# Four normalisations written as one subtraction and one product over four tiles

**Trace summary.** One profiled execution on the slowest core, in us unless ns is written; L12 is line 12 of the kernel. 1 busy time (PEld: TensorE's weight loads), 2 busy tenths in 40 slices (PEclk: granted clock), 3 DMA queues, 4 the chain that ended last, 5 costly groups with the idle time before them and its releaser, 6 DMA issues. The chain is left out here.

```text
span 1018.1 us, 30565 instructions; the slowest of 8 cores (1008.7 to 1018.1 us)
## 1 busy us (share of the span) xinstructions
PE 922.0 (91%) x10129; PEld 602.3 (59%) x10129; DVE 804.1 (79%) x3344; ACT 748.0 (73%) x1526; POOL 635.8 (62%) x1102
## 2 busy tenths in 40 slices
PE   5867998988999999998899899998899999989998
PEld 2545776776746566565566566656556666444444
DVE  5448899999898899788889998988878987575532
ACT  1434676866697897886888788987789789866664
POOL 2697866666685567656747567666467755476432
PEclk9869999999799999999999999999999999999999
DMA  8100000000012101111100111111021101113122
GB/s 178 23 1 10 6 11 6 10 6 7 6 51 57 45 10 42 34 42 42 42 26 23 45 38 42 42 47 42 19 61 38 33 26 55 33 42 105 57 70 64
DMA packets 30855, 39.14 MB, mean 38 GB/s; under 512 B 7336, under 2 KB 30082, under 8 KB 30436
## 3 DMA queue, kind: packets, MB, share of 16 engines
q1 hardware_dynamic: 30700, 37.19, 13.6%
HBM read 33.49 MB, written 3.69 MB: 37 GB/s over the span
## 5 line engine op out<-in xcount | busy, mean ns | idle before, releaser
L1818 ACT ACTIVATE ht<-ps,packed 128x392 f32<-128x392 f32 x512 | 274.0, 588 | 43.8 <-PE ps L1100 25.3
L1110 PE MATMUL ps<-ht,we 128*64 128x392 f32 x1024 | 196.1, 508 | 4.3 <-DVE yg L1465 1.4
L1100 PE MATMUL ps<-xs,we_hi 128*128 128x392 f16 x512 | 170.3, 333 | 8.3 <-DVE yg L1465 3.3
L1100 PE MATMUL ps<-xs,we_lo 128*128 128x392 f16 x512 | 168.5, 329 | 0.0
L1566 POOL TENSOR_TENSOR sc<-sc,mx 113x392 f32<-113x392 f32 x128 | 109.3, 861 | 56.3 <-DVE mx L1286 55.7
L1465 DVE SCALAR_TENSOR_TENSOR yg<-ps,packed,gb 128x392 f32<-128x392 f32 x128 | 77.5, 617 | 54.9 <-DMA gb<-gates 27.8
L1110 PEld LDWEIGHTS ps<-ht,we 128*64 128x64 f32 x1024 | 63.7, 136 | 82.0 <-issue 65.0
L1655 ACT ACT_TABLE_LOAD x72 | 92.4, 1283 | 12.7 <-DMA packed<-in_wts 7.4
L1538 POOL TENSOR_TENSOR rs<-ve,cs 98x4 f32<-98x4 f32 x96 | 98.5, 1027 | 5.2
L1100 PEld LDWEIGHTS ps<-xs,we_hi 128*128 128x128 f16 x512 | 51.3, 100 | 77.0 <-issue 27.3
L1532 POOL TENSOR_TENSOR ve<-mv,cs 98x4 f32<-98x4 f32 x96 | 22.0, 232 | 116.6 <-DVE mv L1239 116.4
(11 more groups left out here) (205 smaller groups left out, 2272.6 us busy)
## 6 DMA issues: line engine op xcount, KB each, us to landing
gb<-gates SPq DMA_DIRECT2D x128, 196.0 KB, 3.7
out_y<-yo SPq DMA_DIRECT2D x32, 98.0 KB
xg<-in_x SPq DMA_DIRECT2D x29, 98.0 KB
bias<-in_rel SPq DMA_DIRECT2D x1, 1200.5 KB, 13.4
bias<-in_w SPq DMA_DIRECT2D x2, 512.0 KB
packed<-in_wts SPq DMA_DIRECT2D x1, 871.5 KB, 6.2
gb<-in_amask SPq DMA_DIRECT2D x2, 300.1 KB
we<-in_w SPq DMA_DIRECT2D x1, 512.0 KB
```

Source lines behind the costliest of these rows:

```text
L1100: last = pe.matmul(bank(f"in{b}", g)[:, 0:GTOK], we1[half][:, 128 * b:128 * (b + 1)], xs[:, g.j % 2, :], start=(half == 0), stop=(half == 1))
L1110: last = pe.matmul(bank(f"out{p}", g)[C * e:C * (e + 1), 0:GTOK], we2[:, b, :], ht[:, b % 8, :], start=(h == 0), stop=(h == 1), skip_group ...
L1818: act.activation(ht[:, b % 8, :], bank(f"in{b}", g)[:, 0:GTOK], ACT.Gelu, bias=be1[:, b:b + 1], scale=1.0 / WSCALE).then_inc(S["h_ready"], 1)
```

**Starting point.**

- median of 3 runs: 1025.2 us (1021.57 to 1025.56)
- profiled execution, time: 1019.95 us
- profiled execution, span of its slowest core: 1018.1 us
- spans of all cores: 1008.7 to 1018.1 us
- TensorE, busy: 922.0 us (91%)
- VectorE, busy: 804.1 us (79%)
- ScalarE, busy: 748.0 us (73%)
- GpSimd, busy: 635.8 us (62%)
- mean granted TensorE clock, slowest core: 0.969

**Computes.**

```python
def _ln(x, w, b, eps=1e-05):
    m = jnp.mean(x, axis=-1, keepdims=True)
    v = jnp.mean((x - m) ** 2, axis=-1, keepdims=True)
    return (x - m) * jax.lax.rsqrt(v + eps) * w + b
y = _ln(x, ln1_w, ln1_b)                      # "1": before the window attention
... # q, k, v of 7x7 windows, softmax with bias and mask, projection
x = x + out
z = _ln(x, ln2_w, ln2_b)                      # "2": before the MLP
h = jax.nn.gelu(z @ fc1_w.T + fc1_b, approximate=False)
h = _ln(h, ln3_w, ln3_b)                      # "3": over 256 channels, not touched
x = x + (h @ fc2_w.T + fc2_b)
t = _to_tokens(x)
t = t + _L1_attn_ref(_ln_t(t), ...)           # "u": before the linear attention
t = t + _L1_ffn_ref(_ln_t(t), ...)            # "x": inside and before the experts
```

**Patch.** Each of the four normalisations becomes one subtraction over the four tiles, with the mean broadcast along the channels, into a new tile `xc`, and one product over the four tiles, with the reciprocal deviation broadcast. The subtractions of 1, 2 and u run on GpSimd (`xc1`, `xc2`, `xcu`), that of x on VectorE (`xc`); all four products run on VectorE. The two small operations of the lessened mean (`mm1`) are gone; ScalarE's copy adds the one instead. The low half of the split of `z` (`zl`) moves from GpSimd to VectorE. The waits follow, as the diff shows.

All hours of the timetable are new, and with them the order of the steps on each engine and the choice of the PSUM banks. The products that nobody reads go from 285 to 161 and stand in other places.

```diff
 FRONT = dict(
-    dve="""sua suc su2 su3 wcen eb st1 mv1 z keA ve ...
+    dve="""sua suc su2 su3 wcen eb st1 mv1 z zl keA ve ...
-    pool="""w1lo bi0 bi1 r1 pw1 mm1 zl keB sub0 sub1 sub2 sub3 r2 pw2 x1b r3 pw3 ru pwu tu""",
+    pool="""w1lo bi0 bi1 r1 pw1 xc1 keB sub0 sub1 sub2 sub3 r2 xc2 pw2 x1b r3 pw3 ru xcu pwu tu""",
 BACK = dict(
-    dve="""t2 stx mvx xn xl lg0 lg1 lg2 top tw oh yg0 yg1 yg2 yg3 fin""",
+    dve="""t2 stx mvx xc xn xl lg0 lg1 lg2 top tw oh yg0 yg1 yg2 yg3 fin""",
...
 AWAKE = """
-    G: 0x9 2x11
     comb: 31x17
-    fc10: 0x5 5x6 7x5 9x10
-    fc2: 5x8 10x7
-    hT1: 4x13
-    k: 1x9 6x5
-    kv: 2x9
-    oT: 1x4 5x4 8x5
-    onT: 1x11 3x13 8x8
-    pT0: 3x5 4x6 31x5
-    proj: 1x5 8x10 9x9
-    q: 0x17 2x9
-    s01: 5x7
-    uT: 2x11
-    z2T: 0x9 8x9
-    zT: 0x14 3x4 4x6
+    fc2: 9x7
+    hT0: 0x11
+    kv: 5x5
+    oT: 1x4 2x4
+    onT: 4x11 8x4 18x10
+    pT0: 2x17
+    proj: 1x5 8x8 9x4 18x5
+    q: 1x9 8x5
+    s01: 1x13
+    uT: 1x8
+    zT: 3x14
 """
...
-        less = sb("less", [TOK, 2, 2, GT])
+        xc = {L: sb(f"xc{L}", [TOK, GT, C]) for L in "12ux"}
...
             def mean_variance(g, L):
-                now(dve, {"1": "mean_1", "2": "z2_ready", "3": "vareps_3", "u": "u_ready", "x": "xn_ready"}[L], g, -2)
+                now(dve, {"1": "vareps_1", "2": "vareps_2", "3": "vareps_3", "u": "vareps_u", "x": "x_v3"}[L], g, -2)
+                if L in "12ux":
+                    now(dve, f"centred_{L}", g, -2)
...
-            def normalize(g, L, dst, tiles, signal):
-                now(dve, f"rstd_{L}", g)
-                for t in range(GT):
-                    last = dve.tensor_scalar(dst[:, t, 0:C], tiles(t), mv[L][:, g.j % 2, t, 0:1], rs[L][:, g.j % 2, t:t + 1],
-                                             ALU.subtract, ALU.mult)
-                last.then_inc(S[signal], 1)
+            def scaled(dst, L, scale):
+                return dve.tensor_tensor(dst[:, :, :], xc[L][:, :, :], scale.unsqueeze(2).to_broadcast([TOK, GT, C]), ALU.mult)
...
             def ln1n(g):
                 now(dve, "zlo_ready", g, -1)
-                now(dve, "mean_1", g)
-                for t in range(GT):
-                    last = dve.tensor_scalar(z[:, t, :], xg[:, g.j % XBUF, C * t:C * (t + 1)], less[:, g.j % 2, 1, t:t + 1],
-                                             rs["1"][:, g.j % 2, t:t + 1], ALU.subtract, ALU.mult)
-                last.then_inc(S["z_ready"], 1)
+                now(dve, "centred_1", g)
+                now(dve, "rstd_1", g)
+                scaled(z, "1", rs["1"][:, g.j % 2, :]).then_inc(S["z_ready"], 1)
...
             def z2n(g):
                 now(dve, "z2lo_ready", g, -1)
-                normalize(g, "2", z2, lambda t: x1[:, t, :], "z2_ready")
+                now(dve, "centred_2", g)
+                now(dve, "rstd_2", g)
+                scaled(z2, "2", rs["2"][:, g.j % 2, :]).then_inc(S["z2_ready"], 1)
... # un and gpn alike
+            def centre_x(g):
+                now(dve, "xn_ready", g, -1)
+                now(dve, "meanvar_x", g)
+                dve.tensor_tensor(xc["x"][:, :, :], tu[:, g.j, :].rearrange("p (t c) -> p t c", c=C),
+                                  mv["x"][:, g.j % 2, :, 0].unsqueeze(2).to_broadcast([TOK, GT, C]), ALU.subtract)\
+                    .then_inc(S["centred_x"], 1)
... # zl on VectorE: the split_low that z2l and ul already use
-            def mean_less(g):
-                now(pool, "z_ready", g, -2)
-                now(pool, "rstd_1", g)
-                pool.tensor_tensor(less[:, g.j % 2, 0, :], ve["1"][:, g.j % 2, :], rs["1"][:, g.j % 2, :], ALU.mult).then_inc(S["mean_1"], 1)
-                now(pool, "mean_1", g, 0, 0)
-                pool.tensor_tensor(less[:, g.j % 2, 1, :], mv["1"][:, g.j % 2, :, 0], less[:, g.j % 2, 0, :], ALU.subtract)\
-                    .then_inc(S["mean_1"], 1)
-            def split_low(g):
-                now(pool, "zhi_ready", g)
-                pool.tensor_tensor(zhl[:, :, 1, :], z[:, :, :], zhl[:, :, 0, :], ALU.subtract).then_inc(S["zlo_ready"], 1)
+            def centre_1(g):
+                now(pool, "z_ready", g, -1)
+                now(pool, "meanvar_1", g)
+                pool.tensor_tensor(xc["1"][:, :, :], xg[:, g.j % XBUF, :].rearrange("p (t c) -> p t c", c=C),
+                                   mv["1"][:, g.j % 2, :, 0].unsqueeze(2).to_broadcast([TOK, GT, C]), ALU.subtract)\
+                    .then_inc(S["centred_1"], 1)
... # centre_2 and centre_u alike, of x1 and tt
-    zh=lambda g: split_high(g, "z", zhl, z, 0.0)
+    zh=lambda g: split_high(g, "z", zhl, z, 1.0)
```

More of the change, by code:

```diff
@@ L114 @@
[L114 to L119, removed]
@@ new lines @@
+    q: 3319 3552 4512 6098 9086 9713 10879 12552 14108 15713 17390 18302 20128 22052 26716 29521 31946 34252
+        36908 39635 43908 45065 46465 49297 51662 54373 56341 58924 61963 64077 69422 70403
+    v: 3348 3809 4427 5346 9398 10051 11537 12582 14398 15780 17465 19760 20456 22121 27124 31292 32242 34996
+        39029 40963 44037 45480 46938 51109 53390 54699 57183 61169 62826 67735 69763 70482
+    s0: 3645 4102 5105 6477 9315 10228 11621 13730 14674 16136 17549 19454 20830 26494 28751 31129 32670 35291
+        37770 40597 44787 45643 48186 50424 53903 55941 58109 60392 62977 67491 69884 70985
@@ new lines @@
+    s1: 3727 4561 5741 7063 9482 10310 12016 13812 15030 16218 17964 20167 21318 27041 29808 31812 33673 36404
+        38791 40881 44869 46504 48268 50970 54234 56023 58759 60852 63666 68012 70173 72152
+    pT0: 5053 6385 7656 8892 10407 11777 13894 15112 16301 18046 19679 21669 24892 28894 31211 32908 35529 38096
+        41039 43791 45759 48351 50507 53217 56105 57858 60934 63582 65863 70122 71785 73635
+    pT1: 5269 6595 7698 9115 10448 12175 13955 15190 16396 18199 19721 21850 25174 28936 31253 32983 35723 38221
+        41603 44112 46792 48429 50548 53258 56197 58061 61064 63852 66135 70255 71860 73691
@@ new lines @@
+    pT2: 5497 6701 7887 9154 10526 12214 14359 15441 16708 18368 19982 22082 26066 28975 31367 33159 35762 38449
+        41781 44739 47014 48538 50731 53297 56482 58191 61245 63924 66446 70591 71916 74037
+    o0: 5545 6568 7795 9241 10574 12339 14248 15527 16634 18341 19844 22414 25507 29142 31727 33315 35943 38982
+        42146 45340 46911 49098 50812 53560 56865 58464 61759 64459 66235 70852 72036 74307
+    pT3: 5572 6769 8154 9193 10621 12253 14473 15480 16828 18407 20021 22286 26174 29047 31613 33234 36504 38539
+        41820 44988 47138 48662 51071 53351 56521 58316 61390 63962 67610 70697 71955 74226
@@ new lines @@
+    o1: 5620 6749 8201 9592 10600 12366 14274 15624 16688 18455 20258 22487 25534 29244 31754 33342 35969 39009
+        42172 45367 47459 49125 51452 53587 56892 58490 61786 64486 68104 70878 72062 74334
+    o2: 5640 6839 8301 9612 10758 12666 14535 15644 16914 18562 20305 22590 26647 29264 31774 33362 37180 39353
+        42192 45387 47479 49145 51472 53607 56912 58962 61806 64506 68124 70899 72083 74354
+    o3: 5701 6898 8329 9641 10786 12695 14634 15673 16989 18602 20381 22618 26676 29293 32015 33391 37208 39382
+        42475 45416 47508 49174 51501 53636 56941 58991 61834 64534 68153 70927 72111 74382
@@ new lines @@
+    oT: 5823 7009 8500 9773 10939 12993 14791 15855 17420 18753 20546 22896 26987 29698 32127 33865 37380 39735
+        42717 45589 47659 49357 51759 53849 57138 59133 62138 65012 68361 71067 72309 74587
+    onT: 6053 7197 8724 10015 11320 13327 15154 16360 17710 19221 20784 24234 27217 30170 32321 34348 37581
+        40024 42922 45837 48502 49658 52276 54056 57346 59352 62596 65760 69295 71256 72727 75060
+    proj: 6176 7320 9002 10138 11703 13463 15348 16550 17863 19370 20942 24433 27464 30659 32444 34641 37852
+        40197 43048 46026 48734 49811 53020 54558 57481 59506 62719 65905 69533 71378 72884 75219
@@ new lines @@
+    hT0: 8116 8822 11410 12505 13376 15229 16790 18676 18997 20747 22441 26839 29628 32090 34311 37030 39780
+        41858 44684 47771 50275 51721 55170 57023 59212 61506 64816 67573 71292 73132 75145 76809
+    hT1: 8238 9267 11500 12726 13425 15743 16943 18816 19258 21187 22544 26951 29762 32206 34803 37134 39818
+        41896 44951 47808 50379 51837 55241 57310 59315 62257 64886 67666 71329 73303 75182 76913
+    fc2: 8545 9818 11846 12850 13578 15926 17081 19078 19536 21526 22687 27254 30026 32518 35105 37618 40374
+        42239 45188 48034 50587 52062 55599 57918 60239 63233 65394 68184 71486 73734 75600 77065
@@ new lines @@
+    mixp0: 20912 39705 61284 78902
+    mixp1: 21073 39995 61576 78982
+    mixp2: 21151 40161 61714 79145
+    mixp3: 21272 40304 61899 79484
+    lp: 21749 21932 22196 22324 22507 22650 29923 34732 40551 40835 41114 45800 48392 50924 53794 54019 62183
+        62220 63748 64941 67811 69838 72239 77397 79653 79690 79868 80094 80165 80335 80372 80729
+    xnT: 22878 23465 24216 26576 29495 33022 34715 37960 42221 43986 44721 48915 52206 54980 57006 60039 63215
```

(139 more changed lines are left out.)

600 lines of the change are left out of this document (227 added, 373 removed).

**Forecast.** TensorE was taken to bound most of the span, fed too slowly only in the first image. Gains of 10 (idle), 3 (clock), 5 (shorter chains) and 10 (unread products) summed to 28 us, so 997 us, range 974 to 1017.

**Outcome.** Change in run time: -5.7%.

The kernel after takes 965.75 us in the median, before it 1024.16 us; the ratio is 0.943, 95% interval 0.940 to 0.946. The medians are over four executions each; one of the kernel after, at 1027.48 us, was in a slower state of the chip, and the ratio leaves it out.

What follows compares the result with a forecast made beforehand.

Steps and rivals of the forecast that it cites:

- VectorE's relief: VectorE over the whole run: loses about 84 us, a tenth of its time, while GpSimd gains some 35 us.
- the price of 414 ns: Four products and one subtraction per group on VectorE, each priced like the addition at 414 ns: 66 us.
- TensorE's useful work stays: TensorE over the span: useful work unchanged; only its idle time, 96 us, and the unread products, 38.9 us, can fall.
- The rest of the run: The other 800 us: shorter chains from statistics to transposes give back a few us of TensorE's idle time, say 5.
- What it buys in the part that VectorE feeds: The 200 us that VectorE feeds: 10 of TensorE's 34 us idle come back, with 3 more from a better clock.
- The unread products: TensorE: 124 fewer of 285 are 17 us; 10 counted as gain, as some merely turns into idle time.
- The other side: GpSimd's three subtractions delay TensorE and its clock falls: about 12 us more, 1037 us; slower by over 0.5%: 0.06.

**Why the prediction was right in direction and missed the size.**

The change replaces four operations for each normalisation by a product and a subtraction over four tiles, and runs everything in an order searched anew. Measured: 965.75 us against 1024.16, ratio 0.943 (0.940 to 0.946). I had forecast 997 us, 974 to 1017.

**The cause.** The gain comes from a lighter VectorE together with an order made for it. The new operations put into the old order gave 1023.7 us (ratio 0.998, interval 0.995 to 1.001), and 1018.7 us (0.994) with GpSimd's subtractions ahead of the power. The new order, with its unread products and PSUM banks, gave 1004.0 us (0.977) with the old operations. Both give 0.943. So some 20 us belong to the order alone (24 by the ratio), 1 to 6 us to the operations alone, and the remaining 28 to 37 of 58 us to the two together. With 40 us of other work given back to VectorE the kernel after took 985.6 us, 20 us more: in the new order VectorE's time counts at about one half (at most, as the added operations also delay the low halves behind them), while in the old order 33 us less of it bought next to nothing. By that rate the 53.6 us that the old operations add to VectorE in the new order make up 27 of the 38 us between 1004.0 and 965.75; the rest was only worked out by difference, and the longer chain was not tried by itself.

**VectorE's relief: right, a little too large.** I had 84 us less and GpSimd 35 more; measured are 71 less (804.1 to 733.3) and 33 more (635.8 to 669.3). The mis-sized term is the price of 414 ns for an operation over 256 elements. It was that of an addition that reads PSUM; the four products and the subtraction read only tiles in SBUF, and the products of `z` took 608 ns in the mean and 425 in the median, as some are held up while GpSimd works. The five came to 86.3 us and not 66; that VectorE's other operations took some 9 us less made up for a part of it.

**"TensorE's useful work stays": the step that failed.** I let the time come from TensorE's idle time (10 us in the first 250 us, 5 in the rest), from unread products (10 of 17 us, the other 7 turning into idle time), and allowed 3 us for the useful products, by a better clock. The number of useful products did stay (9844), but they took 21.4 us less on the slowest core: busy time fell by 39.0 us, of which the unread ones are 17.6 (38.9 to 21.3). The clock has a part in that: the mean granted clock of the slowest core rose from 0.969 to 0.982, a lost share of 31.6 us (0.031 x 1018.1) down to 17.3 (0.018 x 963.2), so up to 14 us where I had 3. What makes up the other 7 us stays open. The clock rose only where both halves of the change were in: it was 0.960 with the new operations in the old order and 0.968 with the old operations in the new one. The second part of the miss is idle time: it fell by 15.9 us (96.1 to 80.2), where my terms come to 8 (10 + 5 - 7).

**The rest of the run: where it failed most.** I wrote that in the other 800 us "shorter chains from statistics to transposes should give back a few, say 5", since TensorE was already busy for 92 us in 100. The front parts of the next three images took 27.3 us less (632.4 to 605.1). Idle time is only 5.6 us of that, close to what I had; 21.7 us are busy time, with 16 products fewer of 6634. With the new order and the old operations these images took 628.9 us, so nearly all of it needs the lighter VectorE as well. I had read a TensorE 92% busy as a TensorE near its limit, and the new order as neutral: its own 20 us, and what it makes of the lighter VectorE, stood in no term of my sum.

**What it buys in the part that VectorE feeds: too small.** I allowed 10 us of TensorE's idle time in the first 250 us and 3 us for its clock. The end of the first image's front part came 27.4 us earlier, of which the new order with the old operations gives 14.0. By TensorE's account 8.6 us of it are idle time and 18.8 busy time, and 134 unread products fewer up to that point (18.9 us) are as much as the latter.

**The unread products: a term without ground.** I counted 10 us for leaving 124 of them out. Leaving all 285 out of the kernel before gave 1027.5 us, ratio 1.003 (1.000 to 1.006), with the clock of the first 250 us down from 0.92 to 0.80; leaving all 161 out of the kernel after gave 972.3 us, 7 us more. They stood in waits. Fewer are needed once the waits are shorter: by these runs that goes with the gain and is no source of it, though no run leaves out just these 124.

**The other side.** I had feared that the subtractions on GpSimd would hold up its order and that the clock would fall. In the old order VectorE did wait 24 us for them; with the subtractions placed earlier it waited 18 us for the power instead, and the median was 5 us lower. In the new order the trace has 3.4 us of waits for the subtraction of `z` and 5.9 for that of `u`, and the clock rose.

**What to carry to other kernels.**

In a kernel with a fixed order on every engine, a cheaper operation and the order are one change: the same operations were worth 0.2% in the old order (0.6% with the subtractions placed earlier) and 3.5% in the new one (from a ratio of 0.977 to 0.943), so neither a trial in the old order nor the busy time removed tells what they bring. A busy share of 92% on TensorE is not a floor; look at how far the work has come at marks along the run (here the end of each image's front part) and at how much of the busy time is filler or low clock before calling the rest useful and fixed. Leaving out filler that keeps the clock is to be priced at nothing until a run without it says otherwise.

**What the runs showed of the hardware.**

VectorE's operations on tiles in SBUF can stand still while GpSimd works. In the kernel before, the four operations of one normalisation 2 took 5.16 us, the longest of them 4494 ns, where the median is 306. VectorE, from its timeline (start us, us):

```profile
84.28 5.16 DVE L1245 TENSOR_SCALAR z<-x,mv,rs 98x64 f32<-98x64 f32 x4
89.53 0.42 DVE L1307 TENSOR_TENSOR x<-ps,xg 98x256 f32<-98x256 f32 x1
```

and GpSimd at that time:

```profile
83.77 0.74 POOL L1572 TENSOR_TENSOR x1b<-x,fc2bias 98x256 f32<-98x256 f32 x1
84.46 1.66 POOL L1566 TENSOR_TENSOR sc<-sc,mx 113x392 f32<-113x392 f32 x2
86.06 0.86 POOL L1558 TENSOR_TENSOR kexp<-kt,cs 128x392 f32<-128x392 f32 x1
86.86 1.86 POOL L1517 TENSOR_TENSOR bias<-ht,gb 113x392 f32<-113x392 f32 x2
91.49 0.36 POOL L1532 TENSOR_TENSOR ve<-mv,cs 98x4 f32<-98x4 f32 x2 [2.77 <-DVE mv L1239]
```

The held operation is the first of the four. It starts while the first of these GpSimd instructions runs and ends at about 88.8 us (84.28 + 4.49), as GpSimd falls idle at 88.72; the other three took 303 ns each. The addition that reads one of its inputs from PSUM is never held in its 32 executions (min, median and longest ns):

```profile
L1307 DVE TENSOR_TENSOR x<-ps,xg x32: 386/415/425, 76.5 to 845.5; 98x256 f32<-98x256 f32 x32
```

The Trainium skill, "SBUF — State Buffer", section "SBUF: two separate sides", says that GpSimd shares one pair of ports with those VectorE operations that have two inputs in SBUF or run in a 2-port mode, as an exclusive lock that whichever starts first keeps for the whole instruction. The trace agrees that VectorE is held and not slowed, but here it was held over the rest of one GpSimd instruction and five more in a row. The new form is not free of it (min, median and longest ns of the products of `z`, kernel after):

```profile
L1248 DVE TENSOR_TENSOR z<-xc,rs x64: 386/425/2724, 23.2 to 800.0; 98x256 f32<-98x256 f32 x64
```

How much of it falls on an operation depends on the order: the product of `u` took 647 ns in the mean with the new operations in the old order and 475 in the new one. The product `kexp`, which reads only SBUF too, differs likewise; first with the new operations in the old order, then in the new one:

```profile
L1264 DVE TENSOR_TENSOR kexp<-kt,cs 128x392 f32<-128x392 f32 x32 | 33.3, 1041 | 1.5 <-PE ps L945 1.1 <-ACT kt L1680 0.4
```

```profile
L1263 DVE TENSOR_TENSOR kexp<-kt,cs 128x392 f32<-128x392 f32 x32 | 20.9, 654 | 5.5 <-ACT kt L1679 5.5
```

With the same operations VectorE's busy time fell by 33 us in the old order and by 71 in the new one. Of the 38 us between them `kexp` makes up 12.4, the four products and the subtraction 9.8 (96.1 to 86.3), and the three low halves of the splits 7.9 (60.6 to 52.7).
